# A gated recurrence behind a two-key attention: queries in 32-row tiles, W_proj loaded first, masks by ScalarE, projections by halves of x

## The edit

The key part of `blk` is replaced by `blk_k`, which holds for each column of `dkv` two heads of a 32-row block in place of eight heads of 128 rows; the query products contract 32 rows each, in row tile r to bank 4 + r, and all signal at once. Three copies of `dq` are ScalarE's, one is VectorE's. `W_proj` is loaded ahead of the first slice of x. Values' products 0 and 1 come ahead of the turns, 2 and 3 between them; all turns go through banks 0 and 1. The mask of the scores is copied into the banks by ScalarE. The high parts of U_r and U_z are made by VectorE, not ScalarE; the order of the splits, the conditions and the residuals changes, and C's and Z's first projections are interleaved by the half k of x. Step 0 takes `keep` from a zeroed tile.

```diff
@@ loads
             weights(W_qT, wqT, wq_in)
+            weights(W_proj, wp, wp_in)
             load_x(0)
-            weights(W_proj, wp, wp_in)
             load_x(1)
@@ TensorE
-            for j in range(2):
-                pe.wait_ge(blk_ready, j + 1)
-                for k in range(KC):
-                    for n in range(2):
-                        i = mm(ps[:, 4 + 2 * k + j, n * 256:(n + 1) * 256], wqT[:, j, k * P:(k + 1) * P],
-                               blk[:, j, n * B // 2:(n + 1) * B // 2, :], start=True, stop=True)
-                    i.then_inc(dq_made, 1)
+            pe.wait_ge(blk_k_ready, 1)
+            for k in range(KC):
+                for j in range(2):
+                    for r in range(4):
+                        rows = slice(32 * r, 32 * r + 32)
+                        i = mm(ps[:, 4 + r].rearrange("p (k g j c) -> p k j g c", k=KC, g=G, j=2)[:, k, j],
+                               wqT[rows, j, k * P:(k + 1) * P],
+                               blk_k[rows, j].rearrange("p (g b) h -> p g (b h)", g=G), start=(k == 0 and j == 0), stop=True, skip_group_check=True)
+            i.then_inc(dq_made, 1)
...
-            turns_early(0, 4, 6)
...
+            pe.wait_ge(blk_ready, 2)
             pe.wait_ge(wp_in, 16)
-            pe.wait_ge(s_ready, 1)
             n_products(0, 2)
             n_products(1, 3)
-            turns_early(1, 5, 7)
+            pe.wait_ge(x_in[0], 16)
+            pe.wait_ge(s_ready, 1)
+            turn(0, 0, 0)
+            turn(0, 1, 1)
             pe.wait_ge(n_act, 1)
+            n_products(2, 2)
+            pe.wait_ge(xT_act, 1)
+            turn(0, 2, 0)
+            pe.wait_ge(xT_dve, 1)
+            turn(0, 3, 1)
+            pe.wait_ge(n_dve, 1)
+            n_products(3, 3)
+            pe.wait_ge(x_in[1], 16)
+            pe.wait_ge(xT_act, 2)
+            turn(1, 0, 0)
...
+            turn(1, 3, 1)
+            pe.wait_ge(xT_act, 4)
...
             def scores_early(n):
-                mm(ps[:, 4 + n, :], ident16[:],
-                   far[:].rearrange("p t (u b) -> p u t b", u=1).broadcast_to([P, 4, TS, GB]),
-                   start=True, stop=False, skip_group_check=True)
+                pe.wait_ge(mask_ready, n + 1)
...
             pe.wait_ge(s_ready, 3)
-            n_products(2, 2)
-            pe.wait_ge(n_dve, 1)
-            n_products(3, 3)
...
             for g in (C, Z):
                 v_products(g, OUT_BANK)
+            pe.wait_ge(scale_ready, 1)
+            v_products(R, IN_BANK)
             attend_early(0)
             attend_early(1)
-            pe.wait_ge(scale_ready, 1)
-            v_products(R, IN_BANK)
...
-            pe.wait_ge(w_hi_ready, 3)
-            pe.wait_ge(w_lo_ready, 3)
-            pe.wait_ge(x_hi_ready, KC)
-            for g in (C, Z):
-                pe.wait_ge(seeded[g], 2)
-                project(g, slice(0, 8), 0)
+            for k in range(KC):
+                pe.wait_ge(x_hi_ready, k + 1)
+                for n, g in enumerate((C, Z)):
+                    if k == 0:
+                        pe.wait_ge(w_hi_ready, n + 1)
+                        pe.wait_ge(w_lo_ready, n + 1)
+                        pe.wait_ge(seeded[g], 1)
+                    project(g, slice(4 * k, 4 * k + 4), 0)
@@ ScalarE
+            queries(0)
+            queries(1)
+            n_copy(0, 2)
+            queries(2)
+            act.wait_ge(consts_ready, 6)
+            act.wait_ge(dq_act, 1)
+            mask(0)
             turned_back_in(0, 0, 0)
-            turned_back_in(0, 2, 4)
-            n_copy(0, 2)
+            n_copy(2, 2)
+            act.wait_ge(dq_act, 2)
+            mask(1)
+            turned_back_in(0, 2, 0)
+            act.wait_ge(dq_act, 3)
+            mask(2)
             turned_back_in(1, 0, 0)
-            turned_back_in(1, 2, 5)
+            turned_back_in(1, 2, 0)
+            act.wait_ge(dq_dve, 1)
+            mask(3)
...
-            n_copy(2, 2)
...
-            n_copy(3, 3)
-            for g in (R, Z, C):
-                nc.scalar.activation(u_part[g][0][:], w_rec[g][:], ACT.Copy, scale=u_scale[:, g:g + 1]
-                                     ).then_inc(u_hi_ready, 1)
+            nc.scalar.activation(u_part[C][0][:], w_rec[C][:], ACT.Copy, scale=u_scale[:, C:C + 1]
+                                 ).then_inc(u_hi_c_ready, 1)
@@ VectorE
+            n_copy(1, 3)
             turned_in(0, 1, 1)
-            turned_in(0, 3, 6)
-            n_copy(1, 3)
+            turned_in(0, 3, 1)
+            n_copy(3, 3)
             turned_in(1, 1, 1)
-            turned_in(1, 3, 7)
+            turned_in(1, 3, 1)
...
+            for g in (R, Z):
+                nc.vector.tensor_scalar(u_part[g][0][:], w_rec[g][:], u_scale[:, g:g + 1], None, ALU.mult
+                                        ).then_inc(u_hi_ready, 1)
+            for n, g in enumerate((R, Z)):
+                dve.wait_ge(u_hi_ready, n + 1)
+                rest_of_u(g)
...
-            dve.wait_ge(v_made, 2)
+            rest_of_w(0, C)
+            rest_of_w(1, Z)
+            dve.wait_ge(v_made, 3)
             condition(0, C, OUT_BANK)
             condition(1, Z, OUT_BANK)
-            rest_of_u(0, R)
+            condition(2, R, IN_BANK)
             for m in range(KC):
                 residual_early(0, m, 0, TS)
             for m in range(KC):
                 residual_early(1, m, 0, GS)
+            for m in range(KC):
+                residual_early(1, m, GS, TS)
             for k in range(KC):
                 rest_of_x1(0, k)
-            condition(2, R, IN_BANK)
-            for m in range(KC):
-                residual_early(1, m, GS, TS)
-            rest_of_u(1, Z)
-            rest_of_u(2, C)
+            rest_of_w(2, R)
+            dve.wait_ge(u_hi_c_ready, 1)
+            rest_of_u(C)
```

More of the change, by code:

```diff
@@ L85, in build @@
         dkv = sb("dkv", [P, 4, B])
-        blk = sb("blk", [P, 4, B, HALF])
+        pair_mask = sb("pair_mask", [P, 2])
+        blk_k = sb("blk_k", [P, 2, B, 2])
+        blk = sb("blk", [P, 2, B, HALF])
         dq = sb("dq", [P, KC, G, 2, GB * HALF])
@@ L125, in build @@
         dkv_ready = sem("dkv_ready")
+        blk_k_ready = sem("blk_k_ready")
         blk_ready = sem("blk_ready")
@@ L131, in build @@
         s_ready = sem("s_ready")
+        mask_ready = sem("mask_ready")
         x_off_made = sem("x_off_made")
@@ L145, in build @@
         u_hi_ready = sem("u_hi_ready")
+        u_hi_c_ready = sem("u_hi_c_ready")
         u_lo_ready = sem("u_lo_ready")
@@ L200, in y_of, with dq_of @@
             return xn[:, pair // PAIRS, pair % PAIRS].rearrange("p (k b t) -> p k b t", k=KC, t=2)
+        def dq_of(r):
+            return dq[:].rearrange("p k g j (b h) -> p (k g j b) h", h=HALF)[:, :, 2 * r:2 * r + 2]
         def x_block(s, k, g):
@@ L290, in _ @@
             pe.wait_ge(wq_in, 16)
-            for j in range(2):
-                pe.wait_ge(blk_ready, j + 1)
-                for k in range(KC):
-                    for n in range(2):
-                        i = mm(ps[:, 4 + 2 * k + j, n * 256:(n + 1) * 256], wqT[:, j, k * P:(k + 1) * P],
-                               blk[:, j, n * B // 2:(n + 1) * B // 2, :], start=True, stop=True)
-                    i.then_inc(dq_made, 1)
-            for j in range(2):
-                i = mm(ps[j * B:(j + 1) * B, 2, 0:B], bq_m[:, j], dkv[:, j], start=True, stop=True)
+            pe.wait_ge(blk_k_ready, 1)
[7 more added lines that the diff above has]
+            i.then_inc(dq_made, 1)
+            for j in range(2):
+                i = mm(ps[j * B:(j + 1) * B, 0, 0:B], bq_m[:, j], dkv[:, j], start=True, stop=True)
             i.then_inc(s_made, 1)
@@ L328, in n_products @@
                         i = mm(ps[j * B:(j + 1) * B, bank, g % 2 * D:(g % 2 + 1) * D],
-                               blk[:, 2 + j, g * GB:(g + 1) * GB, :], wp[:, j, :],
+                               blk[:, j, g * GB:(g + 1) * GB, :], wp[:, j, :],
                                start=(g % 2 == 0), stop=True, skip_group_check=True)
                 i.then_inc(n_made, 1)
-            pe.wait_ge(blk_ready, 4)
+            pe.wait_ge(blk_ready, 2)
             pe.wait_ge(wp_in, 16)
-            pe.wait_ge(s_ready, 1)
             n_products(0, 2)
             n_products(1, 3)
-            turns_early(1, 5, 7)
+            pe.wait_ge(x_in[0], 16)
+            pe.wait_ge(s_ready, 1)
+            turn(0, 0, 0)
+            turn(0, 1, 1)
             pe.wait_ge(n_act, 1)
+            n_products(2, 2)
[8 more added lines that the diff above has]
+            turn(1, 0, 0)
+            pe.wait_ge(xT_dve, 2)
+            turn(1, 1, 1)
+            pe.wait_ge(xT_act, 3)
+            turn(1, 2, 0)
+            pe.wait_ge(xT_dve, 3)
+            turn(1, 3, 1)
+            pe.wait_ge(xT_act, 4)
             for j in range(2):
                 for jj in range(2):
-                    i = mm(ps[:, 2, j:j + 1], wp[:, jj, j * P:(j + 1) * P], bias[:, NV + jj:NV + jj + 1],
```

(99 more changed lines are left out.)

## The computation

```python
# x: (64, 64, 256), cond: (64, 256); 8 batches by 8 columns are the unit of the masks
def cond_attention(x, cond):                      # 16 heads of 16
    q = x @ W_q + b_q
    k1, v1 = split(cond @ W_kv + b_kv)            # one key and value for each batch
    k, v = [no_op_k, k1], [no_op_v, v1]           # two keys: softmax is a sigmoid
    w = softmax(q . k)                            # no 1/sqrt
    return (w @ v) @ W_proj + b_proj
x = x + cond_attention(x, cond)
vz, vr, vh = cond @ C_z + b_z, cond @ C_r + b_r, cond @ C + b
for t in range(64):
    z = sigmoid(x[:, t] @ W_z + h @ U_z + vz)
    r = sigmoid(x[:, t] @ W_r + h @ U_r + vr)
    hh = tanh(x[:, t] @ W + (r * h) @ U + vh)
    h = (1 - z) * h + z * hh                      # h is 0 at the start
out = x + (h of every t)
```

## Baseline

| | |
|---|---|
| time, median of 3 runs | 234.68 us (234.67 to 234.81) |
| the profiled execution's own time | 235.28 us |
| its span | 233.5 us |
| PE / PEld / DVE / ACT busy | 97% / 88% / 83% / 53% |
| granted TensorE clock, mean | 0.995 |
| chain that ended last | PE 89%, DVE 6%, ACT 2%, issue 1% |

### One profiled run, no edit

One profiled execution on the slowest core, in us unless ns is written; L12 is line 12 of the kernel. 1 busy time (PEld: TensorE's weight loads), 2 busy tenths in 40 slices (PEclk: granted clock), 3 DMA queues, 4 the chain that ended last, 5 costly groups with the idle time before them and its releaser, 6 DMA issues.

```text
span 233.5 us, 8635 instructions
## 1 busy us (share of the span) xinstructions
PE 226.1 (97%) x3438; PEld 204.5 (88%) x3438; DVE 192.7 (83%) x1019; ACT 123.0 (53%) x463; POOL 0.2 (0%) x4
## 2 busy tenths in 40 slices
PE   7999989999999999999999999999999999999993
PEld 4886889998999999999999999999999898989762
DVE  2765598998989898989898989999897888787774
ACT  2254865454556465555555554555555656574442
POOL 0000000000000000000000000000000000000000
PEclk9999999999999999999999999999999999999998
DMA  6999000000000000000000000000002121121222
GB/s 204 385 355 381 8 1 4 3 0 3 4 3 0 3 4 3 4 0 4 3 3 3 0 4 3 0 4 4 3 0 93 48 72 67 55 87 49 90 93 90
DMA packets 9047, 12.49 MB, mean 53 GB/s; under 512 B 816, under 2 KB 8496, under 8 KB 8496
## 3 DMA queue, kind: packets, MB, share of 16 engines
q1 hardware_dynamic: 8464, 11.42, 13.8%
q10 hardware_dynamic: 544, 0.52, 0.7%
HBM read 7.75 MB, written 4.19 MB: 51 GB/s over the span
## 4 chain that ended last, share of the span: by engine, by line
PE 89%; DVE 6%; ACT 2%; issue 1%; ACTq 0%
PE ps L270 70%; PE ps L470 5%; PE ps L307 3%; PE ps L498 3%; PE ps L274 2%; PE ps L295 1%; DVE rh L868 1%; PE ps L328 1%; PE ps L284 1%; ACT r_g L700 1%; DVE w_lo L818 1%; DVE rh L867 1%; DVE xT L832 1%; PE ps L355 1%; DVE vcond L825 0%
## 5 line engine op out<-in xcount | busy, mean ns | idle before, releaser
L270 PE MATMUL ps<-h,u 128*128 128x64 f16 x1512 | 64.0, 194 | 0.5
L270 PEld LDWEIGHTS ps<-h,u 128*128 128x128 f16 x1512 | 53.9, 98 | 7.3 <-issue 1.1
L270 PE MATMUL ps<-x_hi,w_hi 128*128 128x256 f32 x192 | 52.9, 304 | 1.2 <-ACT x_hi L653 0.7
L270 PE MATMUL ps<-x_hi,w_lo 128*128 128x256 f32 x192 | 53.8, 296 | 0.0
L700 ACT ACTIVATE r_g<-ps 128x64 f32<-128x64 f32 x126 | 21.3, 221 | 47.2 <-PE ps L270 46.8
L720 ACT ACTIVATE c_g<-ps 128x64 f32<-128x64 f32 x128 | 21.7, 221 | 36.8 <-PE ps L270 36.7
L868 DVE TENSOR_TENSOR rh<-r_g,hs 128x64 f16<-128x64 f32 x126 | 27.9, 222 | 14.9 <-ACT r_g L700 13.0
L270 PE MATMUL ps<-rh,u 128*128 128x64 f16 x756 | 38.6, 195 | 0.5
L270 PEld LDWEIGHTS ps<-x_hi,w_hi 128*128 128x128 f32 x192 | 35.5, 189 | 2.2 <-issue 1.6
L270 PEld LDWEIGHTS ps<-x_hi,w_lo 128*128 128x128 f32 x192 | 36.4, 189 | 0.0
L270 PEld LDWEIGHTS ps<-rh,u 128*128 128x128 f16 x756 | 30.1, 98 | 6.5 <-DVE rh L868 2.9
(11 more groups left out here) (80 smaller groups left out, 262.0 us busy)
## 6 DMA issues: line engine op xcount, KB each, us to landing
xn<-in_x SPq DMA_DIRECT2D x4, 1024.0 KB, 9.5
out<-turned_back SPq DMA_DIRECT2D x32, 128.0 KB, 2.1
wkv<-in_L_cond_W_kv ACTq DMA_DIRECT2D x2, 256.0 KB, 3.5
wqT<-in_W_qT SPq DMA_DIRECT2D x1, 256.0 KB, 4.3
wp<-in_L_cond_W_proj SPq DMA_DIRECT2D x1, 256.0 KB, 7.2
w_rec<-in_L_cond_U_z SPq DMA_DIRECT2D x1, 256.0 KB, 8.8
w_rec<-in_L_cond_U_r SPq DMA_DIRECT2D x1, 256.0 KB, 8.6
w_rec<-in_L_cond_U SPq DMA_DIRECT2D x1, 256.0 KB, 8.9
```

Of the source, the lines that this page charges most:

```text
L270: return mm(dst, lhsT, rhs, start=False, stop=False, skip_group_check=True)
```

## Measured

The kernel now needs 1.1% less time.

The changed kernel took 232.75 us (median of 4 runs, 232.41 to 232.90) against 234.75 us (median of 4) for the kernel before beside it. Now and then an execution of either kernel is several us longer, as one of these four at 239.02 us, and the ratios of this document are estimated without such slow runs. The ratio here is 0.9888, with a 95% interval of 0.9842 to 0.9934: 1.1% faster. The two medians alone give 2.00 us and 0.9915, inside that interval. The profiled execution took 232.77 us, with a span of 231.0 us against 233.5.

What follows compares the result with a forecast made beforehand. TensorE's nearly gapless work was taken to bound the head, with VectorE setting the pace behind attention. Of 3.5 us leaving TensorE's stream, 2.5 us were to reach the recurrence, giving 232.2 us, range 230.9 to 233.7 us.

Steps and rivals of the forecast that it cites:

- the recurrence shifts by what the first projection of x shifts: Recurrence behind the head: its steps repeat unchanged, so the time moves as much as the first projected-x product, 2.5 us.
- row tiles overlap as the scores' column tiles do: Query products at the head: four row tiles run at once, some 1.3 us instead of 3.65, 2.3 us less.
- the masks leave TensorE: Scores: four mask products go from TensorE's stream, each group 0.30 us behind its mask, 1.2 us in all.
- the last values' products move into the turning: Last two values' products, 1.95 us, go ahead of the scores; attention ends near 28.9 us instead of 31.1.
- ScalarE's 13 copies pace the turning: Between queries and scores: 13 copies take 7.4 us from about 8.8, 16.2 at best; scores put at 17.8 us.
- VectorE paces what is behind the scale: Behind the scale: U 2.8 us, W 1.4, conditions 1.6, residuals 0.74 each; rounded x at about 30.2 us, 2.5 earlier.

## Afterwards

### Why the prediction was right, and which of its terms were not

**The outcome.** The prediction was 232.2 us (230.9 to 233.7) for a measured 232.75 us: 2.5 us of gain forecast, 2.0 us measured between the medians. That the sum came this close is in part luck: several of its terms were off and cancel, as told below.

**The main cause.** Two parts bring the whole gain only together. The query products in row tiles overlap and take 1.17 us instead of 3.65 us of TensorE's time. TensorE is then through with them at 8.6 us, and in the old order of loads neither the first slice of x (landed at 9.3 us in the kernel before) nor W_proj (10.0 us) is there. With W_proj loaded first it lands at 6.5 us, and TensorE goes on with the values' products to 10.6 us, by when x has landed (9.4 us). With the one line of the load order put back, the changed kernel took 234.96 us, not to be told from the kernel before (ratio 0.9986, 0.9940 to 1.0032). With the row tiles alone in the kernel before, TensorE stood 1.53 us for x, 0.93 of the 2.30 us arrived at the first projection, and the time was 233.92 us, a ratio of 0.9948. With the tiles' products ordered so that neighbours share their rows (and their PSUM bank), they took 2.81 us, the first projection came 1.51 us later, and the time was 234.86 us. The new order of loads without the row tiles was not run.

**Step: the recurrence shifts by what the first projection of x shifts.** Right. It moved by 2.55 us and the span by 2.5 us. Some 0.25 us of this lies ahead of the queries, where the change does nothing to TensorE's order, so it is chance of the two executions; between the first query product and the first projection the change is worth 2.30 us.

**Step: row tiles overlap as the scores' column tiles do, 1.3 us, 2.3 us less.** Right: 1.17 us, 2.5 us less. The Trainium skill's page "TensorEngine Tiling (Array Packing)", section "Key Properties", says that tiles run their weight loads and matmuls in parallel; the trace agrees, with 32 weight loads of some 187 ns each that all start within 0.8 us (7.3 to 8.1).

**Step: the masks leave TensorE, 1.2 us.** Right in the stream, too large at the end. With the masks made by TensorE again the scores took 1.08 us more, but the first projection came only 0.70 us later. Three of the four masks, 0.92 us, lie ahead of the product that spreads the maxima of U and so hands over to VectorE; there they also fill a wait for these maxima. The fourth comes behind it, where VectorE and not TensorE sets the time. That kernel took 234.29 us.

**Step: the last values' products move into the turning, and attention ends at 28.9 us instead of 31.1.** The end was nearly right (29.4 us); the credit was wrong. With those two products (1.95 us) back behind the scores the kernel took 232.71 us, as fast as the changed one: the scores then start 1.24 us earlier, and the 0.63 us by which the attention is later costs 0.21 us at the first projection. The work was moved from one place on the path to another: some 0.7 us of it fill waits in the turning, the rest delays the scores.

**Step: ScalarE's 13 copies pace the turning, scores at 17.8 us.** The number was near, the mechanism wrong. The scores started at 18.21 us (their masks at 17.98 before). ScalarE was not the limit: in the turning it waited 2.1 us for TensorE (0.78, 0.53 and 0.75 us), and without its four mask copies the scores came no earlier. TensorE's own stream fills the time, with two more values' products in it than before: by the profile it was busy 10.84 of the 11.20 us between 7.0 and 18.2. The loop through two banks, turn and copy and turn again, is on the chain at its end (from 15.24 to 15.90 and from 16.57 to 17.23 us it passes through the copy out of one bank), but TensorE turns into the other bank for most of that time and stands idle 0.24 us at a time at most.

**Step: VectorE paces what is behind the scale, rounded x at 30.2 us.** VectorE does pace it, and the first projection was at 30.19 us, but two errors cancel in that number. The listed terms, 2.8 us for U, 1.4 for W, 1.6 for conditions and 1.5 for two residuals, come to 7.3 us; VectorE took 6.4 us for them (22.76 to 29.14), above all because U's splits took 2.2 us. Behind them, 1.05 us passed before the first projection, for ScalarE's copy into the bank (0.59 us) and its rounding of x (0.34 us), to which the prediction gave no term. The new order there is worth something: with the tail put back as it was, scores to first projection took 12.90 us instead of 11.98. Of these 0.92 us, 0.41 come from VectorE's order (it stood 1.74 us for ScalarE's split of W) and 0.51 from waiting for both halves of rounded x instead of one. That kernel took 234.89 us, 2.1 us more than the changed one; how much of that is more than the 0.92 us stays open within the noise.

**Left out: the order of the loads.** The prediction gave it no term, yet it decides 1.89 us of the trace and 2.2 us of the time. It did the forecast no harm, since the change moves W_proj ahead and both loads were there in time. The trace of before had the figures: the load of x, 1 MB, ahead of W_proj, landed 7.2 us after its issue at 2.12 us, at 9.3 us, while the prediction let the queries end at about 8.8 us. Moved ahead, W_proj (256 KB) landed 4.4 us after its issue; put back behind x it took 7.7 us. The Trainium skill's page "DMA: Bandwidth & Descriptors", section "Queues, rings and completion order", says that each DMA engine takes descriptors in ring order; these two landings agree.

The parts taken out one at a time cost 1.51, 0.70, 0.92, 0.21 and 1.89 us, 5.2 us together, against a gain of 2.30 us for the whole: they are links of one chain and do not add.

### What to carry to other kernels

When products at the head get shorter, ask at once which load the engine meets next: issue the small matrix that can be used first ahead of the large one, or the gain becomes a wait. Order the products of row tiles so that neighbours lie in different rows (and, as here, in different banks). Before crediting work moved off the end of a path, look whether the place it moves to is on the path as well.

### What the runs showed of the hardware

- How far row tiles of 32 rows overlap depends on the order of issue: 32 matmul instructions of 128 columns took 1.17 us with the row block (and the PSUM bank with it) changing at each product, 2.81 us with four products in a row on one block and bank. Rows and bank were not varied apart. The same products over 128 rows, 16 instructions of 256 columns, took 3.65 us.
- The point at which TensorE's products begin to run at their shorter times moved from run to run, while the clock column read 1.00 in all these stretches. Two groups of filling and key/value products show it, in the changed kernel and in the one with the tail as before:

```profile
5.91 1.00 PE L293 MATMUL ps<-small,wkv 128*128 128x64 f32 x8
6.74 0.59 PE L283 MATMUL ps<-zeros 128*128 128x512 bf16 x2
```

```profile
6.77 1.81 PE L293 MATMUL ps<-small,wkv 128*128 128x64 f32 x8
8.37 1.06 PE L283 MATMUL ps<-zeros 128*128 128x512 bf16 x2
```

In the second the same work takes 1.8 times as long, and the longer durations last until about 13.4 us: there the instructions of a values' product go from 634 to 379 ns. In the first they end before 5.9 us. In the traces of the other kernels the start of the queries varied from 6.92 to 7.95 us. The Trainium skill's page "TensorE: Matmul & The Clock Gate", Part 1, "What you observe", says that the time of this rise varies from run to run, by 500 ns either way; the traces agree that it varies, but the trace with the end at 13.4 us lies far outside that figure. Heads of a few microseconds are therefore compared from a point behind it.
